# One PSUM bank per tile from the attention output onwards, exponentials with the maximum as an offset, and new orders of work on four engines

### What is the reference?

```python
def spectral(x):                       # x: (8, 512, 128)
    real = einsum('bti,io->bto', x, cos(theta + theta_noise))
    imag = einsum('bti,io->bto', x, sin(phi + phi_noise))
    return sqrt(real * real + imag * imag)

def attention(x):                      # 16 heads of 8, window of 128 keys back
    q, k, v = heads(x @ wq), heads(x @ wk), heads(x @ wv)
    q, k = apply_rope(q), apply_rope(k)
    mask = (j <= i) & (i - j <= 128)
    probs = softmax(where(mask, q @ k.T * 8 ** -0.5, min))
    return (probs @ v).reshape(...) @ wo

def ffn(x):                            # 128 -> 352 -> 128
    return silu(x @ w1) * (x @ w3) @ w2

x = x + 0.5 * spectral(norm(x))
y = norm(x)
h = y + attention(layernorm(y, g1, b1))
x = x + h + ffn(layernorm(h, g2, b2))
x = x + 0.5 * spectral(norm(x))
```

### What was edited?

In groups 2, 3 and 4, quads 0 and 2 lose their shift matmul. ScalarE computes their exponentials from the unshifted scores with the negated maximum as bias, which needs one instruction for each of the three blocks. From `weighedT` to the second spectral part each tile uses one PSUM bank for everything but its gate product (`CHAIN_BANK`), where before tiles 0 and 1 shared X and Y and all tiles shared the bank of the turned heads. The calls on VectorE, ScalarE, GpSimd and TensorE stand in a new order: tile 0's gate, second residual and second spectral part move from between the attention groups to behind them, nine keep_warm matmuls behind attention go, four between the groups come. The load of the q, k, v weights moves from ScalarE's queue to SyncE's. The diff is cut: renamed banks in helpers (always to `CHAIN_BANK[t]`), further semaphores' names, and the new orders ahead of the attention groups on ScalarE, VectorE and TensorE are left out.

```diff
@@ -50,6 +50,17 @@
 
 
 POOL_NORMS, POOL_GATES, POOL_POWERS = 2, 2, 2
+NORM1_POOL = 2
+OFFSET = ((2, 0), (2, 2), (3, 0), (3, 2), (4, 0), (4, 2))
+def handed_back(g, i):
+    return QUADS * g + i + 1 - sum(o <= (g, i) for o in OFFSET)
 
 
...
@@ -142,14 +154,8 @@
         PROJ_BANK = ((OUT_BANK, Y), (Y, Y), (Y, TURN_BANK))
         V_BANK = (X, Y)
 
-        ATTN_BANK = (X, X, S0, S2)
-        WO_BANK = (Y, Y, S1, S3)
-        N2_BANK = (X, X, S0, S2)
-        UP_BANK = (Y, Y, S1, S3)
-        GATE_BANK = (X, X, S0, S2)
-        DOWN_BANK = (Y, Y, S1, S3)
-        X2T_BANK = (X, X, S0, S2)
-        SPEC2_BANK = (Y, Y, S1, S3)
+        CHAIN_BANK = (Y, TURN_BANK, S0, S2)
+        GATE_BANK = (X, X, S1, S3)
 
         x_in = tuple(sem(f"x_in_{k}") for k in range(len(UNITS)))
...
@@ -225,6 +231,8 @@
                 lo, hi = UNITS[k]
                 src = x[lo * P:hi * P, :].rearrange("(t p) d -> p t d", p=P)
                 sp.dma_start(xt[:, rows(k)], src).then_inc(x_in[k], 16)
+            sp.wait_ge(x_in[0], 16)
+            sp.dma_start(qkv_sb[:], qkv).then_inc(qkv_in, 16)
             sp.wait_ge(x_in[len(UNITS) - 1], 16)
             sp.dma_start(cos_sin[:], tables).then_inc(tables_in, 16)
             sp.dma_start(late_sb[:], late).then_inc(late_in, 16)
...
@@ -308,26 +316,26 @@
                 pool.wait_ge(sq_out[1], t + 1)
                 g.tensor_tensor(mag[:, 1, t], sq[:, 1, t, 0:P], sq[:, 1, t, P:2 * P], ALU.add).then_inc(z_pool_2, 1)
 
+            power(1)
+            power(2)
             ones_columns()
-            power(1)
-            residual_input(0)
-            power(2)
-            residual_input(1)
             norm1(2)
-            residual_input(2)
             rope_both()
-            residual_input(3)
             rope_one(0)
             rope_one(1)
+            residual_input(0)
+            residual_input(1)
+            residual_input(2)
+            norm2(0)
+            norm2(1)
             residual_sum(0)
-            norm2(0)
+            residual_input(3)
             gate(0)
+            gate(1)
+            residual_sum(1)
+            residual_sum(2)
             power_2(0)
-            residual_sum(1)
-            norm2(1)
-            residual_sum(2)
             residual_sum(3)
-            gate(1)
             power_2(1)
 
...
@@ -409,12 +416,21 @@
                 activation(dst[:, :, c, 0:HD], src, ACT.Copy, scale=vmask[:, c:c + 1]).then_inc(vbd_ready, 1)
 
             def exp(g, i):
-                act.wait_ge(shifted, QUADS * g + i + 1)
+                act.wait_ge(shifted, handed_back(g, i))
                 if g > 0:
                     act.wait_ge(turned, QUADS * (g - 1) + i + 1)
                 blocks, cs = layout(g)
                 n = len(blocks) * cs
                 activation(prob[:, i, 0:n], SCORE_BANK[i][:, 0:n], ACT.Exp).then_inc(exp_done, 1)
+            def exp_blocks(g, i):
+                act.wait_ge(max_done, QUADS * g + i + 1)
+                act.wait_ge(turned, QUADS * (g - 1) + i + 1)
+                blocks, cs = layout(g)
+                for m in range(len(blocks)):
+                    part = slice(m * cs, (m + 1) * cs)
+                    ins = activation(prob[:, i, part], SCORE_BANK[i][:, part], ACT.Exp, bias=nmax_offset[:, g, i, m:m + 1])
+                ins.then_inc(exp_done, 1)
 
             def centred_weights():
                 act.wait_ge(spec_c_mm, 1)
...
@@ -537,81 +550,84 @@
             split_heads(2, 0)
             split_heads(2, 1)
             split_heads(2, 2)
+            y_exp(0)
+            y_exp(1)
+            exp(1, 0)
             split_heads(2, 3)
-            o_copy(0)
-            exp(1, 0)
             exp(1, 1)
             exp(1, 2)
             exp(1, 3)
             spread_values(1, 0)
             spread_values(1, 1)
             spread_values(1, 2)
+            o_copy(0)
             spread_values(1, 3)
+            y_exp(2)
+            exp_blocks(2, 0)
+            exp(2, 1)
+            exp_blocks(2, 2)
+            exp(2, 3)
             attn_T(0)
-            exp(2, 0)
-            exp(2, 1)
-            exp(2, 2)
-            exp(2, 3)
+            exp_blocks(3, 0)
+            exp(3, 1)
+            exp_blocks(3, 2)
+            exp(3, 3)
+            o_copy(1)
             h_ln(0)
             h_exp(0)
+            attn_T(1)
+            exp_blocks(4, 0)
             normed2T(0)
-            exp(3, 0)
-            exp(3, 1)
+            exp(4, 1)
+            o_copy(2)
+            exp_blocks(4, 2)
+            exp(4, 3)
             sigmoid_exp(0)
-            exp(3, 2)
-            exp(3, 3)
-            o_copy(1)
-            sigmoid_ln(0)
-            sigmoid_out(0)
-            exp(4, 0)
-            exp(4, 1)
-            turned_x2(0)
-            exp(4, 2)
-            o_copy(2)
-            square_2(0)
-            exp(4, 3)
-            x2_ln(0)
-            mag2_ln(0)
-            x2_exp(0)
-            mag2_exp(0)
-            attn_T(1)
-            o_copy(3)
-            attn_T(2)
             h_ln(1)
             h_exp(1)
+            o_copy(3)
+            sigmoid_ln(0)
+            attn_T(2)
+            normed2T(1)
+            sigmoid_out(0)
             attn_T(3)
             h_ln(2)
             h_exp(2)
-            normed2T(1)
+            sigmoid_exp(1)
+            normed2T(2)
             h_ln(3)
             h_exp(3)
-            normed2T(2)
-            sigmoid_exp(1)
             sigmoid_ln(1)
             sigmoid_out(1)
             normed2T(3)
             sigmoid_exp(2)
+            turned_x2(0)
             sigmoid_ln(2)
             sigmoid_out(2)
             sigmoid_exp(3)
             sigmoid_ln(3)
+            sigmoid_out(3)
             turned_x2(1)
-            sigmoid_out(3)
+            x2_ln(0)
+            square_2(0)
             x2_ln(1)
+            x2_exp(0)
             x2_exp(1)
             square_2(1)
+            mag2_ln(0)
+            x2_ln(2)
+            mag2_exp(0)
             turned_x2(2)
-            x2_ln(2)
             mag2_ln(1)
-            x2_exp(2)
-            mag2_exp(1)
-            square_2(2)
             turned_x2(3)
             x2_ln(3)
+            x2_exp(2)
+            square_2(2)
+            mag2_exp(1)
+            square_2(3)
             mag2_ln(2)
-            square_2(3)
+            x2_exp(3)
             mag2_exp(2)
-            x2_exp(3)
             mag2_ln(3)
             mag2_exp(3)
 
...
@@ -704,7 +720,7 @@
                 dve.wait_ge(scores, QUADS * g + i + 1)
                 blocks, cs = layout(g)
                 n = len(blocks)
-                v.tensor_reduce(nmax[:, g, i, 0:n], SCORE_BANK[i][:, 0:n * cs].rearrange(
+                v.tensor_reduce((nmax_offset if (g, i) in OFFSET else nmax)[:, g, i, 0:n], SCORE_BANK[i][:, 0:n * cs].rearrange(
                     "p (j c) -> p j c", c=cs), AX, ALU.max, negate=True).then_inc(max_done, 1)
 
             def turn(g, i):
...
@@ -718,7 +734,7 @@
 
             def normalise(t):
                 dve.wait_ge(oT_mm, t + 1)
-                oT = TURN_BANK[:, 0:HEADS * (HD + 1)].rearrange("p (h e) -> p h e", h=HEADS)
+                oT = CHAIN_BANK[t][:, 0:HEADS * (HD + 1)].rearrange("p (h e) -> p h e", h=HEADS)
                 v.reciprocal(rden[:, t], oT[:, :, HD]).then_inc(den_done, 1)
                 dve.wait_ge(den_done, t + 1)
                 dst = attn[:, t].rearrange("p (h d) -> p h d", h=HEADS)
...
@@ -821,51 +835,53 @@
             maximum(3, 1)
             maximum(3, 2)
             maximum(3, 3)
-            clamp_up(0)
             turn(3, 0)
             turn(3, 1)
+            residual(0)
             turn(3, 2)
+            h_stats_(0)
             turn(3, 3)
-            weight_up(0)
+            normalise(1)
             maximum(4, 0)
             maximum(4, 1)
             maximum(4, 2)
-            sum_x2(0)
             maximum(4, 3)
             turn(4, 0)
             turn(4, 1)
+            clamp_up(0)
             turn(4, 2)
-            x2_stats_(0)
-            normalise(1)
             turn(4, 3)
-            x3_(0)
-            normalise(2)
             residual(1)
             h_stats_(1)
+            normalise(2)
+            weight_up(0)
             normalise(3)
             residual(2)
             h_stats_(2)
+            clamp_up(1)
             norm2(2)
             residual(3)
             h_stats_(3)
-            clamp_up(1)
+            sum_x2(0)
             norm2(3)
             weight_up(1)
             clamp_up(2)
+            x2_stats_(0)
             weight_up(2)
             clamp_up(3)
+            gate(2)
             sum_x2(1)
-            gate(2)
+            x2_stats_(1)
             weight_up(3)
-            x2_stats_(1)
+            gate(3)
             sum_x2(2)
-            gate(3)
             x2_stats_(2)
             sum_x2(3)
-            x3_(1)
             x2_stats_(3)
+            x3_(0)
             power_2(2)
             power_2(3)
+            x3_(1)
             x3_(2)
             x3_(3)
 
...
```

(200 more changed lines are left out.)

### What does the profiler show before the change?

One profiled execution on the slowest core, in us unless ns is written; L12 is line 12 of the kernel. 1 busy time (PEld: TensorE's weight loads), 2 busy tenths in 40 slices (PEclk: granted clock), 3 DMA queues, 4 the chain that ended last, 5 costly groups with the idle time before them and its releaser, 6 DMA issues.

```text
span 66.6 us, 1896 instructions; the slowest of 8 cores (66.2 to 66.6 us)
## 1 busy us (share of the span) xinstructions
PE 57.7 (87%) x738; PEld 42.6 (64%) x738; DVE 49.1 (74%) x132; ACT 46.5 (70%) x136; POOL 17.8 (27%) x38
## 2 busy tenths in 40 slices
PE   0899939798999999999999999999999997999400
PEld 0325625356767787886789688899975996856100
DVE  1248425489899998999999997999575784884540
ACT  0714999787499999966820992399266599988840
POOL 5601602813697440000240005002027206002000
PEclk9999999999999999999999999999999999999975
DMA  0592198000000000000000000000100000000111
GB/s 0 192 294 49 47 366 289 6 0 0 10 10 0 0 10 0 0 10 0 0 0 0 0 10 0 0 0 10 39 0 0 0 0 0 10 0 0 39 39 39
DMA packets 1720, 2.45 MB, mean 37 GB/s; under 512 B 176, under 2 KB 1200, under 8 KB 1712
## 3 DMA queue, kind: packets, MB, share of 16 engines
q1 hardware_dynamic: 1424, 1.70, 7.8%
q10 hardware_dynamic: 288, 0.63, 3.0%
HBM read 2.07 MB, written 0.26 MB: 35 GB/s over the span
## 4 chain that ended last, share of the span: by engine, by line
PE 59%; ACT 17%; DVE 14%; issue 4%; POOL 1%; POOLq 0%; DVEq 0%
PE ps L1015 12%; PE ps L878 8%; PE ps L981 6%; PE ps L992 6%; PE ps L928 6%; ACT mag L336 4%; PE ps L1067 4%; PE ps L1056 4%; DVE prob_T L717 3%; PE ps L1025 3%; PE ps L883 3%; DVE nmax L707 3%; ACT sig L336 3%; PE ps L960 3%; ACT ln_var L336 2%
## 5 line engine op out<-in xcount | busy, mean ns | idle before, releaser
L336 ACT ACTIVATE prob<-ps 128x480 f32<-128x480 f32 (+1 forms) x20 | 10.5, 578 | 5.8 <-PE ps L992 5.8
L707 DVE TENSOR_REDUCE nmax<-ps 128x3 fp32r<-128x480 f32 (+1 forms) x20 | 12.0, 654 | 0.8 <-PE ps L981 0.6
L717 DVE STREAM_TRANSPOSE prob_T<-prob 128x480 f32<-128x480 f32 (+1 forms) x20 | 12.3, 656 | 0.2
L878 PE MATMUL ps<-ident_b 128*128 128x512 bf16 x26 | 8.8, 450 | 1.9 <-POOL ident_b L244 1.9
L1015 PE MATMUL ps<-prob_T,v_heads 128*36 128x96 f32 (+3 forms) x256 | 9.7, 227 | 0.1
L1015 PEld LDWEIGHTS ps<-prob_T,v_heads 128*36 128x36 f32 x256 | 8.8, 113 | 1.2 <-issue 0.5
L992 PE MATMUL ps<-nmax,ident_r 128*128 128x480 f32 (+1 forms) x20 | 7.4, 432 | 0.1
L336 ACT ACTIVATE ln_var<-mv,const_col 128x1 f32<-128x1 f32 (+1 forms) x17 | 4.6, 290 | 2.4 <-DVE mv L632 2.3
L981 PE MATMUL ps<-rope,q_heads 32*128 32x160 f32 (+4 forms) x128 | 5.6, 304 | 0.0
L878 PEld LDWEIGHTS ps<-ident_b 128*128 128x128 bf16 x26 | 3.0, 117 | 3.7 <-POOL ident_b L244 1.9
L981 PEld LDWEIGHTS ps<-rope,q_heads 32*128 32x128 f32 x128 | 4.4, 185 | 0.9 <-issue 0.3
(11 more groups left out here) (100 smaller groups left out, 113.9 us busy)
## 6 DMA issues: line engine op xcount, KB each, us to landing
late_sb<-late SPq DMA_DIRECT2D x1, 640.0 KB, 5.4
cos_sin<-tables SPq DMA_DIRECT2D x1, 512.0 KB, 3.6
qkv_sb<-qkv ACTq DMA_DIRECT2D x1, 358.0 KB, 5.2
raw<-angles ACTq DMA_DIRECT2D x1, 256.0 KB, 3.6
out<-x SPq DMA_DIRECT2D x4, 64.0 KB, 1.6
xt<-x SPq DMA_DIRECT2D x2, 64.0 KB, 3.6
xt<-x SPq DMA_DIRECT2D x1, 128.0 KB, 5.1
```

What stands on the lines that cost most here:

```text
L336: return nc.scalar.activation(*a, **k)
L707: v.tensor_reduce(nmax[:, g, i, 0:n], SCORE_BANK[i][:, 0:n * cs].rearrange("p (j c) -> p j c", c=cs), AX, ALU.max, negate=True).then_inc(m ...
L717: v.transpose(dst, src).then_inc(turned, 1)
L878: mm(bank.rearrange("p (b n) -> p b n", b=4), ident_b[:, :], ident_b[:].unsqueeze(1).to_broadcast([P, 4, P]), start=True, stop=True)
```

### How long did it take before?

| what | before |
|---|---|
| time, median of 3 runs (lowest to highest) | 68.79 us (68.46 to 68.94) |
| time of the profiled execution | 68.42 us |
| its span, slowest core | 66.6 us |
| PE busy | 57.7 us (87%) |
| DVE busy | 49.1 us (74%) |
| ACT busy | 46.5 us (70%) |
| POOL busy | 17.8 us (27%) |
| mean granted TensorE clock, lowest and highest core | 0.979 and 1.000 |

### What did the forecast say?

The prediction took TensorE and VectorE as full between the attention groups, with VectorE then setting the gain there. It summed 68.8 - 1.75 + 0.75 = 67.8 us, with 66.2 to 69.3 us in 8 of 10 cases.

### Did it help?

The kernel now needs 2.5% less time.

The kernel took 66.92 us (median of 6 runs, 66.74 to 67.19) against 68.62 us before (6 runs, 68.36 to 68.94): a ratio of 0.975, 95% interval 0.971 to 0.979, so 1.7 us faster. The profiled execution took 66.77 us, its spans are 64.7 to 65.0 us on the eight cores, with a mean granted clock of 0.980 to 1.000.

What follows compares the result with a forecast made beforehand.

Steps and rivals of the forecast that it cites:

- VectorE then sets the gain of the attention stage, 1.5 to 2 us: Between the attention groups: VectorE keeps maxima and turns, loses tile 0's work, estimated 1.6 us; stage gains about 1.5 to 2 us.
- Six shifts off TensorE are worth 2.0 to 2.5 us there: Between the attention groups: six shift matmuls leave TensorE, each 0.43 us at most, so 2.0 to 2.5 us.
- The stage behind the groups grows by 0.5 to 1 us, for tile 0's work lands there: Behind the attention groups: tile 0's moved work lands beside tiles 1 to 3, lengthening that stage by 0.5 to 1 us.
- PE's share replaces keep_warm matmuls: Behind the attention groups: TensorE's part of tile 0's moved work takes the place of keep_warm matmuls; no separate size given.
- Three exponentials of 160 columns take 0.91 us: ScalarE in the attention groups: one 160-column activation takes an estimated 0.30 us, three 0.91; six quads cost about 2 us more.
- The start gives 0 to 0.3 us: At the kernel's start: the reordered start was expected to give 0 to 0.3 us.
- The strongest counter case: Behind the groups: ScalarE becomes the limit, tile 0 delays later sigmoids by 2.5 us, groups gain only 1.2; 70.1 us.

### Why was the prediction right in its direction and wrong in its size?

The main cause, shown: between the attention groups two lists were full before, TensorE's and VectorE's. The new order relieves VectorE's and leaves TensorE's as the limit, and only then do the matmuls that the offset removes shorten the kernel. Order and banks without the offset took 68.36 us, the offset in the old order 68.77 us, both together 66.92 us, where before took 68.6 to 68.7. Giving TensorE dummy matmuls in the removed ones' place, the offset kept, took 69.06 us: the whole gain and more was gone (the dummies were somewhat dearer than the shifts). So neither half earns the 1.7 us; they earn it together. That VectorE is the other full list is read from the traces: from the third scores to the fifth it is busy for 11.4 to 11.5 of 11.8 us before and with the offset alone, for 10.2 of 11.7 us with order and banks alone, and for 9.8 of 10.75 us after. No run put work back on VectorE alone.

The prediction forecast 67.8 us and faster. The kernel took 66.92, inside the range, but the gain was 1.7 us against 1.0 in the prediction's own sum, and 67.8 is only 0.8 us below the 68.62 us that before took beside it. The sum had 1.75 us off up to the end of the groups and 0.75 us more behind them. Measured, cut at the end of the last weigh call, it was 0.7 us off and then 0.9 us off, so both terms were further out than their sum; that the total came as near as it did is partly luck. Point by point, each step of the prediction in short and in bold:

- **VectorE then sets the gain of the attention stage, 1.5 to 2 us.** Too large. VectorE lost about as much as was said, 1.75 us of busy time from the third scores to the fifth where 1.6 us were estimated, but that stretch became only 1.05 us shorter, and group 4 up to tile 3's first residual 0.56 us longer, since work of tiles 0 and 1 moved into it: 0.5 us net. VectorE didn't set the gain: with six shifts put back and VectorE's list as it is after, the stretch from the third scores to that residual took 24.8 to 25.7 us, depending on where they stood, against 23.75 before and 23.26 after (sums of two stages, medians over the cores). TensorE's list was the limit there.
- **Six shifts off TensorE are worth 2.0 to 2.5 us there.** Right or somewhat large as a size: put back they cost 1.4 us close to their old places and 2.3 us right ahead of the next shift, and dummies in the latter places cost 2.1 us. Not asked was what holds the pace while the shifts go. In the old order their removal changed nothing (68.77 against 68.66 us): group 2 took 5.43 us from its scores to the next with VectorE busy for 5.37 of them, as before, and in group 3 the next remaining shift still stood behind tile 0's feed-forward product, so that the last exponential ended 5.81 us after the scores started, 5.80 before.
- **The stage behind the groups grows by 0.5 to 1 us, for tile 0's work lands there.** This step failed: it had the wrong sign. From the end of the last weigh call to the end of the span the work took 18.48 us before and 17.57 us after, 0.9 us less; from tile 3's first residual to its second sum it took 9.29 and then 7.97 us. ScalarE did get fuller (4.84 of 5 us instead of 4.42 between 52 and 57 us, its share of the chain 29% instead of 17%). But the prediction added work to a stage whose start it kept, while the change exchanged two tiles: tile 0 finishes later and tile 1 starts 5.0 us earlier (output projection at 42.81 instead of 47.84 us), so its sigmoid begins at 50.93 instead of 53.18 us (core 5); before, ScalarE idled for 1.11, 0.48, 0.58 and 0.64 us between 46.8 and 52.2 us. With tile 1's attention output moved back alone, the three cores with an undisturbed clock took 19.3 us behind the last weigh call and had spans 1.2 to 1.7 us longer than after. This supports the exchange as the cause but doesn't price it: in that run tile 2 also had to wait for tile 1 in VectorE's list, and from tile 3's first residual to its second sum it still took 7.97 us. The gain in this stage isn't free, though: without the offset the stretch from the fifth scores to tile 3's first residual takes 13.06 us instead of 11.95, 1.1 us more, which is why order and banks alone give only 0.2 us.
- **PE's share replaces keep_warm matmuls.** Right, and it matters more than said: with the nine behind attention taken out and nothing in their place the kernel before went from 68.66 to 69.39 us, with a granted clock of 0.57 for 3 us on a core that slowed. The 1.9 us that they take in the chain that ended last was no time to be won: cores with an undisturbed clock kept spans of 66.3 to 66.5 us.
- **Three exponentials of 160 columns take 0.91 us.** Near: 0.96 us for the three. The 399 ns listed for one overlap with their neighbours. The Trainium skill (ScalarE: Activation LUTs, "What ACT_TABLE_LOAD costs") has 280 ns plus 0.833 ns per element for an activation with a pointer as bias, and 93 ns overlap between neighbours: by estimate 413 ns for one and 1.05 us for three. The trace agrees within a tenth.
- **The start gives 0 to 0.3 us.** It gave 0: the first scores came 0.25 us earlier, the third at 27.58 us in both.
- The strongest counter case, in which ScalarE becomes the limit behind the groups and the kernel takes 70.1 us, came true in part (ScalarE's share of the chain is 29% now) but without its price, since the work also began earlier.

What stays open: of the four keep_warm matmuls that the change puts between the groups three stand in the chain of after, with 0.21 to 0.22 us each. Whether they cost that or only fill a wait wasn't tried. Nor were the banks tried without the order; the order needs them, since tile 0's and tile 1's chains now overlap.

### What carries over to other kernels?

Before pricing work that is taken off an engine, ask what stands next in its list at the moment when the others wait for it, and whether a second engine's list is as full: here the same six matmuls were worth nothing in one order and 1.4 to 2.3 us in another. When work moves behind a busy stage, look at what takes its old place; if that is the next tile's chain, the later stage starts earlier and can get shorter while it gets fuller. Filler matmuls in the chain that ended last need not be a gain to be had: here nine of them stood in it with 1.9 us and their removal won nothing, so replace them by real work first, and then take them out.

### What did the runs show of the hardware?

- On a chip with eight cores in the same program, nine filler matmuls fewer let the clock fall on four of eight cores and not on the others: spans of 66.3 to 66.5 against 67.3 to 67.7 us in one execution. Which cores slow differs: over four executions two to six had a mean clock under 0.97, and not the same ones. TensorE's activity ahead of the fall didn't tell them apart: from 48 to 51 us it was busy for 1.98 us on core 5, whose granted clock was 0.61 in the next 3 us, and for 1.99 us on core 0, where it stayed at 1.00; on either its longest pause between 48 and 52 us was 0.59 to 0.60 us.
- Two filler matmuls of 512 bf16 columns took 0.43 us in the chain behind an fp32 product or the turned heads (45.65 and 30.56 us of the run with dummies), but 0.54 us behind a weigh call; and the shift behind them took 0.20 to 0.22 us where right behind a weigh call it takes 0.41. A matmul's price in the chain thus depends on what stands ahead of it. The profile models the ends of matmuls, so a part of the difference may belong to the weigh call itself.
